# Three constant products fewer ahead of six of the eight expanding products

## The edit

For batches 1 to 6 the three constant products are not issued; batches 0 and 7 keep them. The wait for `cT` stays where it is, and no other instruction changes. 18 matmuls of 151 on L547 go.

```diff
             def expand(b):
                 w.wait_ge("cT", 2 * b - 2)
-                keep_busy(3, 2 + 2 * (b % 2))
+                if b == 0 or b == last:
+                    keep_busy(3, 2 + 2 * (b % 2))
                 w.wait_ge("tT", b + 1)
                 w.wait_ge(f"in{b}", 32)
                 for k in range(2):
```

## The computation

```python
def _L0_cond_ref(x, language_ids, lora_A, lora_B, lang_embed):
    A = lora_A[language_ids]
    Bm = lora_B[language_ids]
    emb = lang_embed[language_ids]
    t = jnp.einsum('bsd,brd->bsr', x, A)                 # 256 channels -> rank 16
    lora_out = jnp.einsum('bsr,bdr->bsd', t, Bm) * 1.0   # rank 16 -> 256 channels
    return lora_out + emb[:, None, :]

def _L0_ffn_ref(x, ...):
    xq = _act_fake_quant(x, clip_x[0])   # its scale needs max |x| over all eight batches
    ...                                  # gate and up products, silu, quantise, down product

x = x + _L0_ffn_ref(_L0_cond_ref(x, ...), ...)
x = x + _L1_ffn_ref(_L1_cond_ref(x, ...), ...)           # adapter, layer norm, nine experts, top 2
```

## The kernel as it stood

| | |
|---|---|
| median of three executions | 653.41 us |
| profiled execution: time, span | 653.3 us, 651.6 us |
| mean granted TensorE clock | 0.971 of full |
| PE busy | 599.1 us, 92% |
| DVE, ACT, POOL busy | 505.2, 438.3, 441.8 us |
| L547 (all constant products) | 151 matmuls, 42.3 us |
| PE share of the chain that ended last | 60% |

### Profiler output for the unedited kernel

One profiled execution on the slowest core, in us unless ns is written; L12 is line 12 of the kernel. 1 busy time (PEld: TensorE's weight loads), 2 busy tenths in 40 slices (PEclk: granted clock), 3 DMA queues, 4 the chain that ended last, 5 costly groups with the idle time before them and its releaser, 6 DMA issues.

```text
span 651.6 us, 15669 instructions
## 1 busy us (share of the span) xinstructions
PE 599.1 (92%) x4478; PEld 412.9 (63%) x4482; DVE 505.2 (78%) x1336; ACT 438.3 (67%) x744; POOL 441.8 (68%) x596
## 2 busy tenths in 40 slices
PE   7989889998974488999999999999999999999995
PEld 2243336776752255777777777776777777777774
DVE  5579994888887888898988888888776666666653
ACT  3768997998945457788777878777665444455542
POOL 4115560287876996888877788878888676666544
PEclk8998999999996598999999999999999999999998
DMA  8622001346449147999999999977996666666662
GB/s 260 216 54 86 1 1 50 98 151 214 139 129 323 36 104 173 219 198 189 203 171 182 175 164 191 215 108 126 138 159 116 116 111 112 108 107 116 100 92 34
DMA packets 149378, 89.35 MB, mean 137 GB/s; under 512 B 106788, under 2 KB 142260, under 8 KB 149300
## 3 DMA queue, kind: packets, MB, share of 16 engines
q1 hardware_dynamic: 134596, 68.77, 47.2%
q0 software_dynamic: 14080, 19.54, 18.5%
q10 hardware_dynamic: 624, 0.03, 0.1%
HBM read 44.68 MB, written 18.40 MB: 97 GB/s over the span
## 4 chain that ended last, share of the span: by engine, by line
PE 60%; DVE 14%; POOL 7%; issue 6%; ACT 5%; DMA 4%; SPq 2%; POOLq 1%; DVEq 0%; ACTq 0%
PE ps L691 32%; PE ps L742 17%; POOL big L1675 3%; DMA small<-in_xT 2%; PE ps L670 2%; PE ps L547 2%; DVE small L1190 2%; DVE big L1545 2%; PE ps L542 1%; PE ps L565 1%; PE ps L637 1%; DMA small<-rows,small 1%; POOL big L1694 1%; DVE small L1258 1%; DMA big<-in_low 1%
## 5 line engine op out<-in xcount | busy, mean ns | idle before, releaser
L691 PE MATMUL ps<-big,small 128*128 x1608 | 251.7, 313 | 1.9 <-ACT small L973 1.3
L691 PEld LDWEIGHTS ps<-big,small 128*128 128x128 f16 x1608 | 156.9, 98 | 80.4 <-issue 4.0
L1726 POOL DMA_INDIRECT out<-small x67 | 107.4, 1603 | 74.8 <-DVE small L1512 70.9
L742 PE MATMUL ps<-big,small 128*128 x1105 | 131.3, 273 | 0.1
L742 PEld LDWEIGHTS ps<-big,small 128*128 128x128 f16 x1105 | 105.3, 98 | 11.5 <-issue 0.3
L979 ACT ACTIVATE small<-small 128x704 f16<-128x704 f32 x67 | 52.6, 785 | 77.0 <-DVE small L1487 76.4
L1503 DVE SCALAR_TENSOR_TENSOR small<-small 128x64 f16<-128x64 f32 (+1 forms) x134 | 72.6, 583 | 20.5 <-ACT small L983 20.5
L1694 POOL DMA_INDIRECT small<-rows,small x67 | 76.4, 1140 | 11.0 <-issue 10.8
L1487 DVE SCALAR_TENSOR_TENSOR small<-ps,small 128x704 f32<-128x704 f32 x67 | 63.5, 947 | 24.1 <-PE ps L691 21.7
L983 ACT ACTIVATE small<-small 128x704 f16<-128x704 f32 x67 | 59.1, 882 | 28.1 <-DVE small L1497 28.1
L1702 POOL TENSOR_SCALAR small<-small 128x1 f32<-128x1 f32 x67 | 69.6, 1038 | 0.0
(11 more groups left out here) (261 smaller groups left out, 1056.7 us busy)
## 6 DMA issues: line engine op xcount, KB each, us to landing
big<-in_Wg SPq DMA_DIRECT2D x8, 704.0 KB, 5.0
big<-in_Wu SPq DMA_DIRECT2D x8, 704.0 KB, 8.8
big<-in_Wd SPq DMA_DIRECT2D x8, 640.0 KB, 5.1
rows<-small SPq DMA_DIRECT2D x8, 518.0 KB, 5.0
big<-in_xT SPq DMA_DIRECT2D x8, 512.0 KB, 7.4
small<-in_xT SPq DMA_DIRECT2D x16, 256.0 KB, 4.4
out<-big SPq DMA_DIRECT2D x16, 256.0 KB, 3.9
small<-rows,small POOLq DMA_INDIRECT x67, 3.1
```

The costliest lines, as they stand in the source:

```text
L691: m = e.matmul(ps[:, 2 * j + h, 0:352], xsT_(t)[:, 2 * xp + k, :], bigh[:, bass.ds(o + (4 * j + 2 * wp + k) * I + 352 * h, 352)], start=(n ...
L742: m = e.matmul(ps[:, 7, 0:H], hTE_(t)[:, hc_, :], bigh[:, bass.ds(o + 8 * I + (6 * wp + c) * H, H)], start=(n == 0), stop=(n == len(terms) ...
L1726: e.indirect_dma_start(out=out[:, :], out_offset=bass.IndirectOffsetOnAxis(ap=IT[:, t:t + 1], axis=0), in_=yw_(t), in_offset=None, compute ...
```

## On the chip

The edit hardly moved the run time (-0.49%).

The kernel after takes 650.32 us (median of 14 executions; 654.26 us for the kernel before, beside it). The ratio is 0.9951, with a 95% interval from 0.9935 to 0.9967: 3.2 us less, between 2.2 and 4.3 us. It is taken over the fast runs alone, without the one execution of the kernel before that took 1040.96 us. The two medians by themselves are 3.9 us apart; this document goes by the ratio. The profiled execution took 649.98 us with a span of 648.3 us; that of the kernel before, 653.3 and 651.6 us.

What follows compares the result with a forecast made beforehand. TensorE was taken to carry the chain between 16 and 36 us: six times 0.75 us is 4.5 us, less about 0.3 us for ScalarE's queue, makes 4.2 us; 653.4 - 4.2 is 649.2 us, range 646.8 to 652.2 us.

Steps and rivals of the forecast that it cites:

- TensorE carries the chain of this stretch: Between 16 and 36 us TensorE runs project, constant products and expand without a gap, 2.81 us a turn, 2.06 us without them.
- transfers are not the next limit: In 24 to 28 us the transfers' share has fallen to 0.50; the last batches, issued before, should be there by then.
- the saving goes through to the end: Everything up to the scale of all batches waits for the last expand and its maximum, so 4.2 us should reach the end.
- 0.3 us for ScalarE's queue: ScalarE, with 1.86 us a batch plus two evacuations of transposed weights, may hold an expand back, taking back about 0.3 us.
- The way to the other side: f32 products alone lose the clock: project and expand about 4 us a batch, 659.5 us; unlikely, over 2% slower 0.02.
- a shift may move the low-clock stretch: Behind the weight quantisation, a shift of 4 us may move the low-clock stretch a little; the range allows for it.

## Afterwards

### Why the prediction was right, and what it mis-sized

**The cause.** The kernel became faster because three constant products stood in each of six turns on TensorE, and TensorE set the pace there. With them a turn of project and expand was 1.00 + 0.75 + 1.06 = 2.81 us on the chain; without them it is 2.06 us, still with no gap. Six times 0.75 us is 4.5 us. The last maximum, for which the next stage waits, comes 16.30 to 16.36 us behind the end of batch 2's projection in three profiles of the changed kernel, and 20.82 us behind it in both profiles of the kernel before: 4.5 us less, as the sum says. That the products' own time is the cause is shown by putting in more: with nine instead of three the turn was 4.1 us and the kernel took 8.0 us more than before (5.6 to 10.5), with fifteen it was 5.4 us and the kernel took 14.8 us more (12.6 to 17.1), where the turns say 7.8 and 15.5 us and the same measure of the stage gives 7.76 and 15.54 us. With none ahead of any expand it took 4.7 us less than before (2.6 to 6.9), where 4.5 + 0.75 = 5.2 us were expected and the first stage was 5.2 us shorter (22.5 instead of 27.7 us).

**The price of one product.** Three took 0.75 us, nine 2.05 us, fifteen 3.34 us in the chain: 0.216 us for each one more, and 0.10 us for the bunch. The prediction used the 0.75 us of three as they stood in the chain and so did not need this; to reckon nine or fifteen at 0.25 us each came out too high. The Trainium skill, TensorE: Matmul & The Clock Gate, section "Wait — 56ns, not 53.3ns?", puts a product of 512 columns at the full clock at 215.7 ns from start to start; these traces agree with 0.216 us.

**Point by point.** That TensorE carries the chain of this stretch held. That transfers are not the next limit held: with the products left out their share is 0.38 in 24 to 28 us, and no turn from batch 3 on waits for one. That the saving goes through to the end was borne out in the main, not shown to be whole: the predicted time was 649.2 us, 4.2 us less, and the kernel took 650.32 us, 3.2 us less (2.2 to 4.3). The interval holds the predicted 4.2 us, but not the 4.5 us that the stage saved.

**The step that missed: 0.3 us for ScalarE's queue.** The prediction let ScalarE, with 1.86 us of work in a turn of 2.06 us and two evacuations of weights besides, hold an expand back for some tenths. It held none. Its window of 20 to 24 us, where an evacuation of weights falls, was full (4.00 us), and still the chain shows turn on turn of 2.06 us. The right term was 0.0, and the sum 4.5 us. So it is luck that 4.2 us lies nearer to the measured total than 4.5 us: the 0.3 us were taken off for a wait that did not come. ScalarE's queue did come into play one step further on: with the three products ahead of the last expand left out too, the chain ended through ScalarE (0.69 us of its work on it), and that step was worth 0.4 to 0.5 us, not 0.75 us.

**What is then open: 1.3 us.** By their ratios both timings of the change read 3.2 us (2.2 to 4.3, and 1.6 to 4.7) where the stage saved 4.5 us; the medians of the same timings are 3.9 and 3.3 us apart. No stage behind the first was found that takes the rest back: from the last maximum to the last up product the kernel before took 56.0 and 56.1 us, the changed one 56.1, 54.5 and 56.1 us; from there to the first expert product it took 161.8 and 162.6 us before, and 162.6, 161.4 and 161.4 us after; the expert stage took 390.4 and 394.6 us before, and 391.4, 392.3 and 391.3 us after. If later stages kept a fixed 29% of a shift, fifteen products would have cost 11.0 us, and they cost at least 12.6 us. A small loss that works in one direction only can't be told from the spread of single executions here.

**The way to the other side.** The prediction's strongest way to a slower kernel was that f32 products alone lose the clock. They don't in this stretch: with no constant product ahead of any expand the granted clock stayed at 1.00 from 16 to 32 us, and the last project took 0.99 us, where one at the lower clock took 1.94 us. (The time given for this case was 659.5 us; its own terms, 653.4 + 6, make 659.4.) The clock that fell at about 9 us in seven of eight profiles, behind 2.0 to 2.7 us without a matmul, was back by 14 us in all of them. The remark that a shift may move the low-clock stretch fits what the profiles show: in two of three profiles of the changed kernel the clock fell at 36 to 37 us, in both profiles of the kernel before at 50 us. But in the remaining profile of the changed kernel it fell at 45 us, so the place varies between executions of one kernel, and it can't be put down to the shift.

### What to carry to other kernels

Constant products that keep TensorE's clock up cost their full time where TensorE itself carries the chain, here 0.216 us each and 0.10 us for each bunch. In front of a wait they were all but free (ahead of the first expand, where a transfer held TensorE up later anyway, leaving them out moved the projection of batch 2 by 0.24 us at most). In this stretch of project and expand back to back the granted clock needed no help; that does not hold for all work without a gap, as the fall behind small products below shows. To judge a change of under 1%, read it from the stage in several profiles: the stage repeated within 0.4 us (within 0.06 us when counted from a point behind the unsteady start), while the executions of the kernel before, the one of 1040.96 us apart, spread from 651.5 to 658.5 us.

### What the runs showed that had not been expected

**The fall of the clock is not fixed to a place.** At about 9 us it fell to 0.50 (1.2 GHz) in seven of eight profiles, behind waits of 2.0 to 2.7 us; in one it did not, with the same products and a wait of 3.0 us. A later fall came at 50 us in both profiles of the kernel before and at 45 us in the first of the kernel after, behind 3.1 us without a matmul, and at 47 us in the third profile of that kernel, 1.2 us behind a wait of 2.0 us. With nine products TensorE waited 3.1 us at the same point of its work and the clock stayed at 1.00 (0.60 us for two products just behind the wait, instead of 1.04, in its timeline):

```profile
57.40 0.60 PE L802 MATMUL ps<-small 128*128 128x512 bf16 x2 [3.12 <-DVE big L1545]
```

In two profiles of the kernel after, in that with no product ahead of any expand and in that with fifteen, it fell at another place: behind a wait of only 0.8 us (1.2 us with no product) and then some 2 us of 32 small f32 products of ten columns that count as busy. In the other four profiles TensorE waited 0.8 us and did the same products there, and the clock stayed up. Windows of the kernel after in its second profile:

```profile
34.00:35.00 1.00, 1.00 (x15) 1.00 (x15) 0.46 (x2) 0.00 (x0) 0.00 (x0) 1.00 0.13 29
35.00:36.00 1.00, 1.00 (x21) 1.00 (x19) 0.57 (x4) 0.72 (x2) 0.00 (x0) 1.00 0.31 82
36.00:37.00 1.00, 1.00 (x9) 0.94 (x8) 0.78 (x2) 0.73 (x2) 0.00 (x0) 0.51 0.00 1
37.00:38.00 1.00, 1.00 (x3) 0.30 (x2) 0.86 (x6) 0.00 (x0) 0.00 (x0) 0.50 0.25 75
```

The Trainium skill, TensorE: Matmul & The Clock Gate, section "What's actually happening", calls the number of slow products at the start of one and the same kernel "run-variable"; these traces agree: the fourteen constant products at the start took between 4.51 and 5.54 us in the eight profiles.

**An earlier fall was not dearer.** Where the clock fell at this earlier place alone, the gate and up products began 0.9 to 1.4 us later behind the last maximum, but the last of them came 54.4 or 54.5 us behind it instead of 56.0 us. Two things differ there: the later fall of the clock does not come, and VectorE and GpSimd meet in another order, so that TensorE waits for VectorE less long (0.85 us at the first such wait, instead of 3.12 us). With nine products the wait was 3.12 us and the clock stayed up, and the last up product came 54.9 us behind the maximum; so most of the difference seems to be the later fall. This was not tried by itself. As to the order: in the first profile of the kernel before, the cast of a 128x1024 tile on VectorE (L1135) took 1.78 us while GpSimd worked on L1655:

```profile
46.94 3.66 POOL L1655 TENSOR_TENSOR big<-small 128x512 f32<-128x512 f32 x2 [1.47 <-ACT small L1031]
47.66 1.78 DVE L1135 CAST small<-big 128x1024 bf16<-128x1024 int8 x1
```

In the second profile of the kernel after the same cast began between two of GpSimd's instructions and took 0.68 us:

```profile
43.33 0.68 DVE L1136 CAST small<-big 128x1024 bf16<-128x1024 int8 x1
...
43.77 1.40 POOL L1656 TENSOR_TENSOR big<-small 128x512 f32<-128x512 f32 x1 [1.11 <-ACT small L1032]
```

The cast took 1.75 to 1.79 us in five profiles and 0.68 or 0.69 us in the three with the fall at the earlier place alone. VectorE's step ahead of it (L1105) took 1.87 us in this profile instead of 0.90 us, so a part was only moved. And in the first profile of the kernel before that step took its 0.90 us with GpSimd at work for all but 0.09 us of it. That the two slow each other was not tried by itself, and these rows alone do not show it.
